# Packing attention matmuls into parts of the PE array and starting two expert blocks before the routing is known

### What is the reference?

```python
# x: 8 x 256 x 256; context: 8 x 120 x 256; 4 kv heads of 16; 8 experts, top 2
n1 = layernorm(x)
q, k, v = rope(n1 @ Wq), rope(ctx @ Wk), ctx @ Wv      # the 4 query groups are summed
p = softmax(q . k / 4)                                  # per head, over 120 keys
x = x + tanh(g0) * mean_over_heads(p @ v) @ Wo
n2 = layernorm(x)
probs = softmax(n2 @ gate_w.T); w, idx = top_k(probs, 2); w = w / sum(w)
for e in experts:                                       # combine = scatter of w to idx
    g, u = split(n2 @ gate_up[e].T)
    y += combine[:, e] * ((silu(g) * u) @ down[e].T)
out = x + tanh(g1) * y
```

### What does the change do?

Attention: the four heads' score matmul of a tile, one of 480 columns on 128 rows, becomes two of 240 columns on 64 rows each, written to different PSUM banks. The softmax sums come from the exponentials' own accumulation instead of a column of ones beside V; their reciprocals are spread, transposed and copied by ACT. The product with V now has V as the stationary operand, 256 moving columns per head, and each head's result goes to its own 32 partitions, so it arrives transposed; the router's term shares that tile. The transposition of the output is gone, and `normalise_o` multiplies with the transposed reciprocals.

Routing: the first two blocks belong to expert 0 and hold only its rows of batches 0 to 3. Where these are fewer than 256, a hole of filler rows is left, and later rows of expert 0 come behind it. Their list is read after batch 3's inversion, and their rows are gathered during batch 6 and 7. Blocks 0 and 1 are written out ahead of the loop on PE, ACT and DVE, interleaved with the last batch's ranks, inversion and table work; the matmuls of `stay_warm` are gone, and the loop starts at block 2. Filler rows move from the end to the front of the scratch and the output.

```diff
+LEAD = 2
+NBLK = (2 * T + LEAD * P + E * (P - 1)) // P
 NCOL = NBLK + 5
 FULL = 2 * T // P
-PAIRS = (FULL - 1) // 2
+PAIRS = (FULL - LEAD) // 2
...
-        o_ps = misc[:, 0:TB * OW].rearrange("p (j h d) -> p j h d", j=TB, h=KVH)
-        oT_ps = misc[0:KO, OT_AT:OT_AT + S]
-
-        def score_ps(j):
-            return sc[:, j, 0:KVH * A].rearrange("p (h a) -> p h a", h=KVH)
+        o_ps, rden_ps = misc[:, 0:S], misc[:, S:2 * S]
+
+        def score_ps(j, hh):
+            at = (PAIR * j + hh % PAIR) * A
+            return sc[:, hh // PAIR, at:at + A]
 
...
+            def gather_lead():
+
+                pool.wait_ge(lead_ready, 1)
+                pool.wait_ge(rows_filler, 16)
+                pool.wait_ge(lead_rows_out, 16 * (LEAD_SET + 1))
+                for s in range(LEAD):
+                    gather(s, s % 2, token_lead[:, s:s + 1], ready=S * (SETS[LEAD_SET][-1] + 1))
...
                         mark_places(b, PICKS)
+                        if b == 4:
+                            gather_lead()
...
+            def copy_shares(b):
+                act.wait_ge(rden_psum, b + 1)
+                if b >= 1:
+                    act.wait_ge(oT_ready, b)
+                nc.scalar.activation(rdenT[:, :], rden_ps, ACT.Copy).then_inc(rden_copied, 1)
...
-                    ins = nc.scalar.activation(probs[:, b % 2, j, hh, :], score_ps(j)[:, hh, :], ACT.Exp,
-                                               bias=shift[:, j, hh:hh + 1], scale=rs[:, t:t + 1])
+                    ins = nc.scalar.activation(probs[:, b % 2, j, hh, :], score_ps(j, hh), ACT.Exp,
+                                               bias=shift[:, hh // PAIR, j, hh % PAIR:hh % PAIR + 1], scale=rs[:, t:t + 1],
+                                               accum_out=den_of[:, b % 2, j, hh:hh + 1])
...
             stage(1, 1)
+            second_odds(NS - 1)
+            gate(0, 0)
+            x_high(1, 1)
+            gate(0, 1)
+            h_high(0, 0)
+            split_high(1, 0)
+            gate(1, 0)
+            h_high(0, 1)
+            stage(2, 0)
+            x_high(2, 0)
+            stage(3, 1)
+            split_high(1, 1)
+            gate(1, 1)
+            h_high(1, 0)
+            split_high(1, 2)
             act.wait_ge(tables_ready, 1)
-            step(0, 0, first=True)
             with act.Fori(0, PAIRS) as i:
-                step(i * 2 + 1, 1)
...
-            def scores(b, j):
-
-                if j == 0:
-                    pe.wait_ge(qrot_ready, b + 1)
-                    pe.wait_ge(kbd_ready, 1 if b < KEYS[0][1] else 2 if b < KEYS[1][1] else 3)
+            def scores(b):
+
+                pe.wait_ge(qrot_ready, b + 1)
+                pe.wait_ge(kbd_ready, 1 if b < KEYS[0][1] else 2 if b < KEYS[1][1] else 3)
                 if b >= 1:
-                    pe.wait_ge(exp_done, TB * (b - 1) + j + 1)
-                nc.tensor.matmul(sc[:, j, 0:KVH * A], qrot[:, b % 2, P * j:P * (j + 1)],
-                                 kbd[:, b, :, :].rearrange("p h a -> p (h a)"), start=True, stop=True).then_inc(s_psum, 1)
+                    pe.wait_ge(exp_done, TB * b)
+                for j in range(TB):
+                    for q in range(PAIR):
+                        rows = slice(HR * PAIR * q, HR * PAIR * (q + 1))
+                        mm = nc.tensor.matmul(sc[:, q, PAIR * A * j:PAIR * A * (j + 1)], qrot[rows, b % 2, P * j:P * (j + 1)],
+                                              kbd[rows, b, :, :].rearrange("p h a -> p (h a)"), start=True, stop=True)
+                mm.then_inc(s_psum, 1)
 
...
+            def transpose_shares(b):
+                pe.wait_ge(spread_ready, b + 1)
                 if b >= 1:
                     pe.wait_ge(oT_ready, b)
-                pe.wait_ge(pT_copied, TB * b + j + 1)
+                for j in range(TB):
+                    mm = nc.tensor.matmul(rden_ps[:, P * j:P * (j + 1)], spread[:, j, :, :].rearrange("p h d -> p (h d)"),
+                                          ident, start=True, stop=True)
+                mm.then_inc(rden_psum, 1)
+
+            def mix_values(b):
+
+                pe.wait_ge(rden_copied, b + 1)
+                quad = lambda ap, n: ap[QUAD * n:QUAD * (n + 1), :]
+                for k in range(KC):
+                    nc.tensor.matmul(quad(o_ps, k), gc_quad[:, k, :], xT_all[:, k, S * b:S * (b + 1)],
+                                     start=True, stop=False)
+                pe.wait_ge(pT_copied, TB * (b + 1))
                 for hh in range(KVH):
-                    mm = nc.tensor.matmul(o_ps[:, j, hh, :], probsT[:, hh, P * j:P * (j + 1)], v[:, b, hh, :],
-                                          start=True, stop=True)
-                if j == TB - 1:
-                    mm.then_inc(o_psum, 1)
-
-            def transpose_o(b):
-                pe.wait_ge(on_ready, b + 1)
-                for k in range(KC):
-                    nc.tensor.matmul(misc[KVH * HD:KO, OT_AT:OT_AT + S], gc[:, k, :], xT_all[:, k, S * b:S * (b + 1)],
-                                     start=(k == 0), stop=(k == KC - 1))
-                for j in range(TB):
-                    mm = nc.tensor.transpose(misc[0:KVH * HD, OT_AT + P * j:OT_AT + P * (j + 1)],
-                                             on[:, j, :, :].rearrange("p h d -> p (h d)"), ident)
-                mm.then_inc(oT_psum, 1)
+                    mm = nc.tensor.matmul(quad(o_ps, hh), v[:, b, hh, :], probsT[:, hh, :], start=(hh >= KC), stop=True)
+                mm.then_inc(o_psum, 1)
 
...
+                if g == LEAD_SET:
+                    pe.wait_ge(chosen_ready, g + 1)
+                    for t in range(z):
+                        nc.tensor.matmul(count_ps, ones_bf[:, :], chosen[:, t, :], start=(t == 0), stop=(t == z - 1))
                 nc.tensor.matmul(out, ones_bf[:, :], base_bf[:, :, :].broadcast_to([P, wide, E]), start=True, stop=False)
+                if g > LEAD_SET:
+                    nc.tensor.matmul(out, ones_bf[:, :], hole_bf[:, :, :].broadcast_to([P, wide, E]), start=False, stop=False)
...
+            late = SETS[NS - 3][0]
+            pe.wait_ge(lead_expert_set, 1)
+            e = pe.value_load(lead_expert[0:1, 0:1], min_val=0, max_val=E - 1)
             pe.wait_ge(pT_copied, TB * B)
-            stay_warm(4)
             transpose_x(0)
+            expand(0, 0, 0, e)
+            pe.wait_ge(x2_ready, B)
+            for b in SETS[NS - 3]:
+                invert(b, late, B - 1)
+            ranks(NS - 1)
+            pe.wait_ge(ends_read, 1)
+            expand(0, 0, 1, e)
+            transpose_x(1)
+            invert(B - 2, late, B - 1)
+            invert(B - 1, late, B - 1)
+            transpose_h(0, 0)
+            expand(1, 1, 0, e)
+            transpose_h(0, 1)
+            pe.wait_ge(token_at_ready, 1)
+            contract(0, 0, e)
+            transpose_x(2)
+            expand(1, 1, 1, e)
+            transpose_h(1, 0)
+            contract(0, 1, e)
             pe.wait_ge(experts_ready, 1)
-            step(0, 0, first=True)
...
             def normalise_o(b):
                 dve.wait_ge(o_psum, b + 1)
                 if b >= 1:
-                    dve.wait_ge(oT_psum, b)
-                link(V.reciprocal(rden[:, :, :], o_ps[:, :, :, HD]))
-                V.tensor_tensor(on[:, :, :, :], o_ps[:, :, :, 0:HD],
-                                rden[:, :, :].rearrange("p j (h o) -> p j h o", o=1).broadcast_to([P, TB, KVH, HD]),
-                                ALU.mult).then_inc(on_ready, 1)
+                    dve.wait_ge(att_psum, b)
+                V.tensor_tensor(oT[:, :], o_ps, rdenT[:, :], ALU.mult).then_inc(oT_ready, 1)
+
+            def spread_shares(b):
+
+                dve.wait_ge(exp_done, TB * (b + 1))
+                if b == 0:
+                    dve.wait_ge(fills, 8)
+                else:
+                    dve.wait_ge(rden_psum, b)
+                link(V.reciprocal(rden[:, :, :], den_of[:, b % 2, :, :]))
+                V.tensor_copy(spread[:, :, :, 0:HD], rden[:, :, :].rearrange("p j (h o) -> p j h o", o=1)
+                              .broadcast_to([P, TB, KVH, HD])).then_inc(spread_ready, 1)
 
...
+            def leave_hole():
+
+                link(V.tensor_scalar(hole[0:1, :], count_ps[0:1, 0:1], -1.0, float(LEAD * P), ALU.mult, ALU.add))
+                V.tensor_scalar(hole_bf[0:1, 0, 0:1], hole[0:1, :], 0.0, None, ALU.max).then_inc(hole_ready, 1)
...
+            ranks_of_picks(NS - 1)
+            V.tensor_copy(ends_f[:, :], rank_ps[:, TB, :]).then_inc(ends_read, 1)
+            slots(NS - 1)
+            mark_slots(B - 1)
+            mark_last_places()
+            product(0, 0)
+            x_low(1, 1)
+
+            dve.wait_ge(ends_read, 1)
...
+            product(0, 1)
+            find_tokens()
...
+            h_low(0, 0)
...
+            product(1, 0)
+            h_low(0, 1)
+            x_low(2, 0)
...
+            product(1, 1)
+            h_low(1, 0)
+            weigh(0)
```

(177 more changed lines are left out.)

390 lines of the change are left out of this document (147 added, 243 removed).

### What does the profiler show before the change?

The page is one execution under the profiler, slowest core; times in us unless marked ns, Lnnn a source line. Parts: engine busy times, 40 slices in busy tenths (PEclk is TensorE's granted clock), DMA queues, the critical chain, the costliest instruction groups (busy, mean ns, idle before and its releaser), DMA issues.

```text
span 458.7 us, 10836 instructions
## 1 busy us (share of the span) xinstructions
PE 424.3 (92%) x2486; PEld 351.6 (77%) x2487; DVE 215.3 (47%) x571; ACT 199.7 (44%) x389; POOL 262.4 (57%) x264
## 2 busy tenths in 40 slices
PE   6989999877899999999999999999999999999940
PEld 5555666654688888888888888898888889888840
DVE  2554778667634344443444434443443434434330
ACT  2467754501473336435525633463337326433210
POOL 3108478695279427954953982299328945953221
PEclk9998897865999999999999999999999999999995
DMA  8950021922134411642541462135312551112211
GB/s 278 398 227 24 24 88 56 315 92 67 36 106 123 132 24 23 206 125 36 174 147 23 115 196 57 23 103 168 96 23 44 188 136 23 23 25 36 38 26 11
DMA packets 19564, 46.54 MB, mean 101 GB/s; under 512 B 2365, under 2 KB 13701, under 8 KB 16453
## 3 DMA queue, kind: packets, MB, share of 16 engines
q1 hardware_dynamic: 11632, 35.20, 22.3%
q0 software_dynamic: 6720, 9.64, 11.8%
q10 hardware_dynamic: 1188, 1.44, 0.9%
HBM read 37.54 MB, written 9.00 MB: 101 GB/s over the span
## 4 chain that ended last, share of the span: by engine, by line
PE 82%; DVE 5%; POOL 4%; DMA 3%; ACT 2%; issue 2%; POOLq 1%; SPq 0%; DVEq 0%
PE att L975 20%; PE sc L955 20%; PE misc L955 10%; PE qbank L955 10%; PE pT L965 6%; PE sc L792 3%; DMA x<-in_x 2%; POOL dn L451 2%; PE att L939 2%; PE misc L808 2%; PE att L831 1%; PE pT L800 1%; PE sc L774 1%; PE misc L816 1%; PE att L756 1%
## 5 line engine op out<-in xcount | busy, mean ns | idle before, releaser
L499 POOL DMA_INDIRECT out<-xT_all,index_out x34 | 54.5, 1604 | 109.4 <-DVE xT_all L1348 105.4
L975 PE MATMUL att<-dn,hT 128*128 x816 | 113.9, 288 | 1.5 <-DVE hT L1326 1.4
L975 PEld LDWEIGHTS att<-dn,hT 128*128 128x128 f32 x816 | 101.3, 189 | 2.0 <-issue 1.9
L955 PE MATMUL sc<-gu,xT 128*128 x408 | 101.9, 398 | 0.0
L955 PEld LDWEIGHTS sc<-gu,xT 128*128 128x128 f32 x408 | 74.1, 188 | 14.2
L955 PE MATMUL misc<-gu,xT 128*128 x204 | 80.0, 392 | 1.6 <-ACT xT L678 0.8
L955 PE MATMUL qbank<-gu,xT 128*128 x204 | 79.9, 392 | 0.0
L385 POOL TENSOR_TENSOR gu<-wraw,gu 128x2048 f32 x14 | 64.5, 4620 | 9.2 <-ACT gu L595 7.1
L1322 DVE TENSOR_TENSOR xT_all<-xT_all,sc 128x512 f32<-128x512 f32 x34 | 23.4, 688 | 87.2 <-ACT xT_all L685 87.2
L685 ACT ACTIVATE xT_all<-misc 128x512 f32<-128x512 f32 x34 | 20.3, 598 | 74.7 <-PE qbank L955 71.8
L1322 DVE TENSOR_TENSOR xT_all<-xT_all,qbank 128x512 f32<-128x512 f32 x34 | 23.4, 687 | 57.6 <-ACT xT_all L685 57.6
(11 more groups left out here) (157 smaller groups left out, 511.1 us busy)
## 6 DMA issues: line engine op xcount, KB each, us to landing
wraw<-in_gu SPq DMA_DIRECT2D x16, 1024.0 KB, 5.5
wraw<-in_dn SPq DMA_DIRECT2D x8, 1024.0 KB, 5.0
x<-in_x SPq DMA_DIRECT2D x8, 266.0 KB, 12.2
xT_all<-in_xT SPq DMA_DIRECT2D x4, 512.0 KB, 11.7
out<-x SPq DMA_DIRECT2D x8, 256.0 KB, 2.2
rows_scratch<-x SPq DMA_DIRECT2D x3, 532.0 KB, 3.9
xT_all<-rows_scratch,index_in POOLq DMA_INDIRECT x37, 2.9
out<-xT_all,index_out POOLq DMA_INDIRECT x34, 3.9
```

The source lines that it names most:

```text
L499: nc.gpsimd.indirect_dma_start(out=out_d, out_offset=bass.IndirectOffsetOnAxis(ap=index, axis=0), in_=y[:, r, :], in_offset=None, compute_ ...
L955: mm = nc.tensor.matmul(bank[2 * hf + n][:, :], xT[:, par, xp, k, :], gu_part(where, wp, k * 2 * I + col, HALF), start=(k == 0 and xp == 0 ...
L975: mm = nc.tensor.matmul(bank[6][:, 0:D], hT[:, hf, hp, j * P:(j + 1) * P], dn_part(where, wp, (hf * JH + j) * D, D), start=(hf == 0 and j ...
```

### How long did it take before?

| | before |
|---|---|
| median of 3 runs (lowest to highest) | 459.91 us (458.91 to 460.35) |
| the profiled execution's own time / its span | 460.46 us / 458.7 us |
| busy share of PE, DVE, ACT, POOL | 92%, 47%, 44%, 57% |
| mean granted PE clock | 0.949 |

### What happened to the run time?

New time over old: 1.0104, so slower.

| | before | after |
|---|---|---|
| median (lowest to highest) of 10 runs | 459.75 us (456.96 to 462.21) | 464.87 us (461.01 to 466.29) |
| ratio, 95% interval | | 1.0104 (1.0074 to 1.0134) |
| profiled execution / span | 460.46 / 458.7 us | 462.16 / 460.4 us |
| mean granted PE clock | 0.949 | 0.938 |

The kernel became 1% slower.

The account below looks back on a forecast made before the run. PE was taken to bound attention, and the routing chain the stretch before the expert stage. One block of 9.4 us and 4.4 us, attention's 6 us included, made 13.8 us saved: 446, rounded to 445 us, between 435 and 455.

Parts of the forecast that it names:

- its sum: Over the whole kernel: one block of 9.4 us and 4.4 us saved, attention's 6 us included, together 13.8 us.
- block 2's first matmul at 120 us: At the expert loop's start: block 2 begins at 120 us, attention's gain included, where block 1 began at 124.4 us.
- the 32 blocks behind are unchanged: In the expert stage behind blocks 0 and 1: the other 32 blocks run as before, 9.4 us each in steady state.
- 6 us over the loop: In attention: PE needs some 2 us less per batch, DVE caps the gain at a quarter; 6 us saved in all.
- DVE as the new limit: In attention: DVE, busy for 7.46 of 10 us, caps the gain at a quarter once PE needs less.
- The early blocks fill idle time: Between attention and the expert stage: blocks 0 and 1 fill the routing's idle time, saving one block of 9.4 us.
- a delay by PE's and DVE's queues: In the routing: the early blocks' PE and DVE work delays inversion and tables, as queues are in order; no separate size.
- The strongest other side: Slower, about 464 us: array parts in turn, last routing some 5 us late, a 35th block of 9.4 us; chance 0.04.

### Why was the prediction wrong?

The change was forecast at 445 us and took 464.87, against 459.75 before. Its attention part, run alone, took 452.47 us; the part with the early blocks, which was to save a block and more, cost 12.4 us on top of that. That part is the main cause of the outcome. The step that failed is its sum: block 2's first matmul at 120 us and "the 32 blocks behind are unchanged", together 13.8 us. In the traces 8.0 us were there at block 2's first matmul (125.96 us, before 133.99), 1.6 at block 3's, and at the end the kernel was 1.7 us behind. The losses were found in four places.

- **Attention: the mechanism right, the agreement partly luck.** The forecast gave it 6 us over the loop, with DVE as the new limit. With attention's part alone the kernel gained 6.8 us (459.27 to 452.47). But the loop itself gained 10.4 us up to the last batch's residual (the addition that ends attention), and 3.1 of them were lost again before the row list. PE's busy share in the window from 65 us fell from 10.00 to 6.69 of 10 us in the changed kernel and DVE's rose from 7.46 to 9.61 (9.19 in the window before it, in which no weight split of GpSimd lengthens it). That DVE is the limit is read from these shares; no run relieved it. The parts of the array do run beside each other: a batch's scores took 1.08 us for two tiles, where each tile had taken 0.81. The Trainium skill, "TensorEngine Tiling (Array Packing)", section "PSUM Bottleneck", says that after a fourfold speedup by packing the emptying of PSUM may become the limit; here DVE as a whole fills up, and no run shows whether its reads of PSUM are the limit.

- **The early blocks fill idle time: true for PE up to 111 us, wrong for the chain.** From the last batch's residual to the row list it took 16.7 us instead of 9.3. The forecast allowed for a delay by PE's and DVE's queues and left out GpSimd's, which counts most. With faster attention GpSimd marks the places for the row list without a pause from 83.6 us on, so that with attention's part alone the span is already 12.4 us. The two early gathers, issued by GpSimd, stand 3.2 us between its marks; with plain transfers of the same size from another queue, which also bring the rows sooner, the span was 13.8 us and the kernel 3.6 us faster. Computing the ranks (each row's place among its expert's rows) ahead of block 0's matmuls on PE gained nothing (464.76 us): DVE's wait for PE became one for GpSimd. DVE's queue has a smaller part, as forecast: from its last marks to the list it took 4.62 us instead of 3.36, with block 0's products in between.

- **The lookup behind the list.** The kernel before gathers block 0 straight from the head of the list. Block 2 has to be looked up through the table that says where each block's rows begin in the list, so from list to the first block's copied input it takes 9.9 us (109.48 to 119.38) instead of 5.8 with attention alone (103.01 to 108.83). The forecast had not counted this; it is read from the traces, and no run took it away. PE meanwhile is busy for 2.48 of 7.60 us (111 to 118.6 us), without the matmuls of `stay_warm`, and block 1's second half behind it takes 5.26 us at a granted clock of 0.51, where block 0's took 3.00 at 1.00. No run put those matmuls back, or that half ahead of the wait.

- **"The 32 blocks behind are unchanged": wrong at both ends.** At the front, from block 2's copied input to block 3's it took 18.4 us instead of 9.8, the largest single loss. The piece tables on DVE (which weight pieces are split at each block), which block 1's product has to wait for, ran while GpSimd split expert 1's first weights, and one multiplication with both inputs in SBUF took 5.45 us instead of 0.54. With the splits held back until the tables were done, the kernel took 460.12 us. At the end the closing loop runs one round more, which finds no block; with one round fewer the kernel took 462.35 us, and the stretch from block 33 to the end 26.5 us instead of 28.7. Both together, with block 4's gather kept ahead of the splits, gave 454.79 us, 10.1 of the 12.4 us.

- **The strongest other side came near the time by luck.** About 464 us was put down to array parts running in turn, to routing waiting about 5 us behind the early blocks, and to a 35th block. The array parts overlap, 34 blocks run, and only the late routing was there, through GpSimd more than through PE.

The two traces of attention alone and of the whole change add up. Up to the first block that needs the row list (block 0 alone, block 2 in the whole) the change is 10.55 us later (2.13 at the residual, 4.34 to the list, 4.08 to the block's input). It has two blocks behind it by then, which take 13.50 us with attention alone (108.83 to 122.33). Then it loses 8.93 us between blocks 2 and 3, 0.59 in the steady loop and 3.13 at the end: 10.55 - 13.50 + 8.93 + 0.59 + 3.13 = 9.70 us, the difference of the spans 460.4 and 450.7. So with the later losses mended, but not the late list, the early blocks gain nothing here: block 33 then starts at 424.80 us, and at 425.15 with attention alone, and the kernel takes 454.79 us against 452.47. That they can't pay is not shown: an estimate from the single runs, 454.79 less the 3.6 us of the gathers taken off GpSimd, gives 451.2 us, and no run joined the two.

What stays open: 3 us of PE's stand ahead of the last block, which two rounds left at 5.09 us where attention alone has 2.14; and the rest of the 2.3 us between 454.79 and 452.47.

### What carries over to other kernels?

Before filling idle time on the busiest engine, see whether the chain that ends it runs through a queue that the filling also uses; here that took back much of the gain. Ask which engine sets the chain (here GpSimd, 57% busy over the whole, but without a pause in the stretch that counted), and count there every transfer that it issues and every lookup that stands in front of the next block. When a change moves operations in time, look for what they now run beside: an operation that took 0.54 us by itself took ten times that beside one of GpSimd.

### What did the runs show of the hardware?

A DVE multiplication of two SBUF operands took 5.45 us beside a GpSimd subtraction of 4.61 us on SBUF data and ended 0.4 us behind it; the same operation took 0.54 us when the subtraction was held. A DVE copy of 8 columns took 1.85 us in the same way, and 0.16 when the split was held. A DVE product with one operand in PSUM kept its 0.69 us beside such a subtraction. In attention a pair of DVE products of two SBUF operands took 3.26 us beside GpSimd's subtractions of smaller pieces (67.15 to 72.60 us), and 1.38 at 84.43 us, where there is no such subtraction; two small operations ahead of it took 1.18 and 1.20 us, and 0.20 and 0.18 with attention alone, where they start before the subtraction. It can go the other way: in the run with plain transfers for the early rows, a GpSimd operation that takes 0.20 us elsewhere took 0.75 beside a DVE product of two SBUF operands of 0.73 us that started 0.05 us ahead of it. The Trainium skill, "SBUF — State Buffer", section "Who interferes with whom", says that a DVE instruction with two SBUF inputs contends with a GpSimd instruction that reads SBUF; for the products these runs agree; the copy has one SBUF input, so this sentence does not cover it. The section also says that issue order decides who blocks: in the trace the DVE operation of 5.45 us is shown to start 0.42 us ahead of the GpSimd one, and it was DVE that waited, so the starts shown do not settle the order here.

An empty round of a loop with runtime conditions, on PE, ACT and DVE, cost about 2 us at the end of the kernel: 28.2 to 29.3 us from block 33 to the end in four runs with three rounds, 26.5 and 27.6 in two with two, so 0.6 to 2.8 us by single traces.
